# First three rotation sums on VectorE, ones of later stacks copied by SyncE, and a new order of all steps

**Profiler page.** How to read it: one execution, slowest core, us unless ns; L and a number is a source line. 1 busy time by engine, 2 the same in 40 slices (tenths; PEclk the granted TensorE clock), 3 DMA queues, 4 the chain that set the end, 5 groups by cost and what they waited for, 6 DMA issues and landing times.

```text
span 178.6 us, 3622 instructions; the slowest of 8 cores (175.5 to 178.6 us)
## 1 busy us (share of the span) xinstructions
PE 164.3 (92%) x1218; PEld 112.6 (63%) x1219; DVE 111.9 (63%) x285; ACT 89.7 (50%) x182; POOL 102.7 (57%) x129
## 2 busy tenths in 40 slices
...
GB/s 100 255 345 322 297 265 22 28 31 164 72 176 64 0 2 0 0 4 0 205 308 262 252 187 119 135 102 136 137 135 151 151 98 0 4 0 4 0 1 117
DMA packets 8449, 20.76 MB, mean 116 GB/s; under 512 B 2032, under 2 KB 2160, under 8 KB 8048
## 3 DMA queue, kind: packets, MB, share of 16 engines
...
## 4 chain that ended last, share of the span: by engine, by line
PE 52%; DMA 14%; DVE 12%; issue 9%; POOL 4%; ACT 4%; SPq 3%; DVEq 0%; ACTq 0%
PE ps L1046 24%; PE ps L1142 10%; DMA probs<-wv 10%; PE ps L1168 7%; PE ps L1114 6%; DMA raw_end<-wo 4%; DVE rec L933 2%; DVE max_parts L904 2%; POOL w_hl L555 2%; PE ps L1054 2%; PE ps L1185 2%; DVE junk L912 1%; POOL slots L561 1%; SPq L461 1%; ACT slots L760 1%
## 5 line engine op out<-in xcount | busy, mean ns | idle before, releaser
L760 ACT ACTIVATE probs<-ps 128x384 f32<-128x384 f32 (+3 forms) x57 | 26.9, 523 | 14.5 <-PE ps L1142 11.9
L1046 PE MATMUL ps<-xT,w_hl 128*128 128x512 f32 (+1 forms) x120 | 30.8, 408 | 0.3 <-DVE slots L876 0.3
L1142 PE MATMUL ps<-stack 104*128 104x128 f32 (+6 forms) x112 | 28.0, 348 | 0.6 <-ACT probs L760 0.4
L1046 PEld LDWEIGHTS ps<-xT,w_hl 128*128 128x128 f32 x120 | 22.8, 195 | 5.7 <-issue 1.6
L912 DVE CUSTOM_DVE_ANT_0 junk<-ps,max_mask 128x128 bf16<-128x128 f32 (+3 forms) x32 | 14.0, 488 | 16.5 <-PE ps L1114 16.5
L1046 PE MATMUL ps<-w_hl,xT 128*128 128x512 f32 x96 | 23.8, 396 | 0.1
L1142 PEld LDWEIGHTS ps<-stack 104*128 104x128 f32 x112 | 17.2, 188 | 9.8 <-ACT probs L760 5.0
L1114 PE MATMUL ps<-k_high,q_diag 64*128 64x512 f32 (+3 forms) x96 | 18.8, 418 | 2.8 <-DVE maxes L912 1.2
L1046 PEld LDWEIGHTS ps<-w_hl,xT 128*128 128x128 f32 x96 | 17.5, 188 | 5.1 <-issue 1.3
L598 POOL TENSOR_SCALAR_AFFINE_SELECT probs<-probs 128x256 f32<-128x256 f32 x18 | 8.1, 452 | 21.9 <-ACT probs L760 21.7
L904 DVE TENSOR_REDUCE max_parts<-ps 128x2 f32<-128x1024 f32 x16 | 19.5, 1222 | 1.1 <-PE ps L1114 1.1
...
## 6 DMA issues: line engine op xcount, KB each, us to landing
...
```

The costliest lines, as they stand in the source:

```text
L760: nc.scalar.activation(dst, src, ACT.Exp, scale=SCALE).then_inc(exp_done, 1)
L1046: done = mm(out_ap, stationary(a), moving(b), start=first and p == 0, stop=last_of_group and p == 2)
L1142: last = mm(bank[:, at:at + cols], stack_of(g)[0:SROWS, pair, j * P:(j + 1) * P], stack_of(g)[0:SROWS, pair, S + 2 * OWN * j:], start=at = ...
```

**Starting point.**

- time before, median of 3 runs: 184.44 us (181.97 to 185.11)
- time of the profiled execution: 180.33 us
- its span, slowest core (all cores 175.5 to 178.6): 178.6 us
- TensorE busy: 164.3 us, 92%
- VectorE busy: 111.9 us, 63%
- GpSimd busy: 102.7 us, 57%
- ScalarE busy: 89.7 us, 50%
- filler products of `idle` (L1054), 78: 11.8 us
- one maximum of `reduce` with its mask (L912), mean of 32: 488 ns
- one sum of `add` (L561), mean of 12: 1298 ns
- chain that ended last: TensorE, DMA, VectorE: 52%, 14%, 12%

**Task.**

```python
def _L0_attn_ref(x, wq, wk, wv, wo):          # x: (2, 1024, 512), 32 heads of 16
    q, k, v = ((x @ w).reshape(b, s, H, HD) for w in (wq, wk, wv))
    q, k = _apply_rotary(q, cos, sin), _apply_rotary(k, cos, sin)
    scores = jnp.einsum('bqhd,bkhd->bhqk', q, k) * scale      # causal mask
    probs = jax.nn.softmax(scores, axis=-1)
    return jnp.einsum('bhqk,bkhd->bqhd', probs, v).reshape(b, s, d) @ wo

x = x + _L0_attn_ref(_layernorm(x), wq, wk, wv, wo)
# router: softmax over 8 experts, top 2, their weights normalised
# lora = sum over the two of weight * (xn @ A_e.T) @ B_e.T * 2.0
x = x + (xn @ W_base.T + b_base + lora)       # xn = _layernorm(x)
```

**Patch.** Three `add` steps (K 0 0, Q 0 0, K 0 1) go from GpSimd to VectorE. GpSimd writes the ones of stack 0 only; SyncE copies them into stacks 1 and 2 by a transfer ahead of the first load of each, and the steps for it on GpSimd go. The whole plan has a new order, with 41 `idle` fillers instead of 78, and the order of three shared banks changes. In the diff the plan is cut.

```diff
--- before.py
+++ after.py
@@ -39,7 +39,7 @@
 W_ORDER = (("V", 0), ("V", 1), ("V", 2), ("V", 3), ("Q", 0), ("K", 0), ("K", 3), ("Q", 1), ("Q", 2), ("Q", 3), ("K", 1), ("K", 2))
 MORE_BANKS_FROM = 5
 SETS = 3
-ADD_ON_DVE = ()
+ADD_ON_DVE = (("K", 0, 0), ("Q", 0, 0), ("K", 0, 1))
 SMALL_TILES = 2
 THETA = 10000.0
 EPS = 1e-5
@@ -89,72 +89,71 @@
 
 
 PLAN = """
...
-    T_low 7; K 0 0 3; Q 0 0 0; mult K 0 0; W V 0; K 0 1 0; W V 1; W_low V 0; swap K 0 0; Q 0 0 1; W V 2; K 0 1 1; W V 3; add K 0 0;
-    Q 0 0 2; W K 2; K 1 0 0; W K 3; W_low V 1; high K 0 0; Q 0 0 3; W Q 2; K 0 1 2; mult Q 0 0; low K 0 0; W Q 3; K 0 1 3; K 1 0 1;
-    swap Q 0 0; W_low V 2; K 1 0 2; mult K 0 1; add Q 0 0; K 1 0 3; swap K 0 1; V 0 0; W_low V 3; high Q 0 0; mult K 1 0; V 0 1;
-    diag 0 0; load 0 1; V 0 2; add K 0 1; swap K 1 0; own 1; V 0 3; V 1 0; own 0; add K 1 0; V 1 1; diag 0 1; V 1 2; low Q 0 0; V 1 3;
-    high K 0 1; high K 1 0; M 0 0 0; load 0 0; low K 0 1; M 0 1 0; reduce 0 0 0; copy_V 0; reduce 1 0 0; reduce 0 1 0; M 0 2 0;
...
-    reduce 0 7 1; add Q 3 0; V 4 0; mult K 3 1; V 4 1; high Q 3 0; V 4 2; swap K 3 1; low Q 3 0; rows 0; reduce 1 7 1; V 4 3;
-    negate 0; V 5 0; add K 3 1; copy_V 4; V 5 1; fill 0; rows 1; high K 3 1; V 5 2; negate 1; V 5 3; low K 3 1; V 6 0; copy_V 5;
-    S 0 0; V 7 0; exp 0 0; fill 1; V 7 1; V 7 2; S 0 1; S 0 2; exp 0 1; V 6 1; exp 0 2; V 6 2; S 0 3; S 0 4; exp 0 3; V 6 3; exp 0 4;
-    mask 0 0; V 7 3; copy_V 6; S 0 5; end_load 0; copy_V 7; S 0 6; M 1 0 0; M 1 1 0; end_load 2; exp 0 5; reduce 2 0 0; PV 0 0;
-    reduce 3 0 0; exp 0 6; end_load 3; reduce 2 1 0; S 0 7; reduce 3 1 0; end_load 4; S 0 8; exp 0 7; end_load 5; M 1 2 0; exp 0 8;
-    mask 0 1; S 0 9; reduce 2 2 0; M 1 3 0; exp 0 9; reduce 3 2 0; S 0 10; mask 0 2; reduce 2 3 0; S 1 0; load 2 1; PV 0 1;
...
-    PV 4 1; idle 1; load 7 0; exp 4 10; mask 4 2; reduce 6 6 0; att_high 1 0 2; mask 4 3; PV 4 2; att_low 1 0 2; PV 4 3; reduce 7 6 0;
-    reduce 6 6 1; M 3 7 0; idle 6; O 4 0 2; reduce 7 6 1; load 7 3; reduce 6 7 0; M 3 7 1; idle 12; late_ones; load 6 3; reduce 7 7 0;
-    reduce 6 7 1; reduce 7 7 1; load 6 2; rows 6; negate 6; WO 0 0 2; idle 7; fill 6; load 6 0; rows 7; S 5 0; negate 7; load 6 1;
...
-    stats3 0; WO 3 1 2; idle 6; xn 0; rstd3 0; x1 1; XT 0; idle 13; stats3 1; XT_high 0; xn 1; rstd3 1; XT_low 0; XT 1; idle 2;
-    route 0; idle 4; XT_high 1; XT_low 1; BASE 0 0; idle 3; top_two 0; route 1; weigh 0; mix 0; BASE 0 1; top_two 1; HT 0; BASE 0 2;
-    HT_high 0; BASE 0 3; HT_low 0; weigh 1; BASE 1 0; mix 1; B 0; HT 1; y 0; BASE 1 1; HT_high 1; BASE 1 2; HT_low 1; BASE 1 3; B 1;
...
+    W_low Q 1; K 0 1 0; swap K 0 0; Q 0 0 1; W V 0; add K 0 0; Q 0 0 2; W V 1; W_low V 0; Q 0 0 3; W V 2; K 0 1 1; mult Q 0 0;
+    high K 0 0; W_low V 1; K 0 1 2; W V 3; K 0 1 3; W K 2; low K 0 0; K 1 0 0; mult K 0 1; W K 3; K 1 0 1; W_low V 2; swap Q 0 0;
+    K 1 0 2; W Q 2; add Q 0 0; K 1 0 3; W_low V 3; W Q 3; V 0 0; V 0 1; mult K 1 0; W_low K 2; high Q 0 0; V 0 2; diag 0 1; load 0 1;
+    swap K 0 1; V 0 3; W_low K 3; own 0; add K 0 1; V 1 0; diag 0 0; low Q 0 0; V 1 1; M 0 0 0; high K 0 1; M 0 1 0; reduce 0 0 0;
+    V 1 2; reduce 1 0 0; own 1; low K 0 1; reduce 0 1 0; V 1 3; reduce 1 1 0; copy_V 0; M 0 2 0; W_low Q 2; M 0 3 0; copy_V 1;
...
+    add K 2 1; V 3 0; reduce 1 6 1; V 3 1; low K 2 0; V 3 2; V 3 3; low Q 2 0; mult K 3 0; copy_V 3; M 0 7 0; M 0 7 1; diag 1 1;
+    swap K 3 0; Q 3 0 0; high K 2 1; reduce 0 7 0; Q 3 0 1; diag 2 1; low K 2 1; Q 3 0 2; reduce 1 7 0; reduce 0 7 1; diag 1 0;
+    Q 3 0 3; add K 3 0; reduce 1 7 1; K 3 1 0; mult Q 3 0; K 3 1 1; K 3 1 2; K 3 1 3; mult K 3 1; M 1 0 0; M 1 1 0; V 4 0; V 4 1;
+    reduce 2 0 0; reduce 3 0 0; rows 0; reduce 2 1 0; V 4 2; negate 0; reduce 3 1 0; fill 0; V 4 3; swap Q 3 0; copy_V 4; M 1 2 0;
+    M 1 3 0; reduce 2 2 0; high K 3 0; rows 1; V 5 0; reduce 3 2 0; negate 1; low K 3 0; reduce 2 3 0; V 5 1; swap K 3 1; V 5 2;
+    add Q 3 0; reduce 3 3 0; S 0 0; S 0 1; exp 0 0; V 5 3; high Q 3 0; V 6 0; copy_V 5; low Q 3 0; V 6 1; exp 0 1; S 0 2; V 6 2;
...
+    reduce 6 6 1; negate 5; mask 4 1; WT 7; reduce 7 6 1; M 3 7 0; idle 2; fill 5; load 7 2; WT 8; reduce 6 7 0; M 3 7 1; WT 9;
+    PV 4 1; load 6 2; mask 4 2; exp 4 10; reduce 7 7 0; reduce 6 7 1; PV 4 2; mask 4 3; reduce 7 7 1; load 6 0; WT_low 5; PV 4 3;
+    rows 6; divide 1 0 2; S 5 0; S 5 1; exp 5 0; S 5 2; S 5 3; exp 5 1; S 5 4; negate 6; load 6 1; S 5 5; O 4 0 2; WO 0 0 2; fill 6;
...
+    WO 3 0 1; idle 9; x1 0; att_high 3 1 2; att_low 3 1 2; stats3 0; WO 3 1 2; idle 13; x1 1; rstd3 0; xn 0; stats3 1; XT 0; idle 7;
+    XT_high 0; xn 1; rstd3 1; XT_low 0; XT 1; route 0; XT_high 1; XT_low 1; BASE 0 0; top_two 0; BASE 1 0; BASE 1 1; weigh 0; mix 0;
+    route 1; HT 0; top_two 1; BASE 0 1; BASE 0 2; weigh 1; HT_high 0; BASE 0 3; HT_low 0; mix 1; B 0; HT 1; y 0; BASE 1 2; HT_high 1;
+    BASE 1 3; HT_low 1; B 1; y 1
 """
 
 
 
-SHARED_BANKS = "2 3 6 7 6 7 6 7 6 7 6 7 6 7 6 7 6 7 7 6 6 7 6 6 6 6 6 6"
+SHARED_BANKS = "2 3 6 7 6 7 6 7 6 7 6 7 6 7 6 7 6 7 6 7 6 7 6 6 6 6 6 6"
 
 
 def make_plan():
@@ -319,6 +318,7 @@
         diag_ready = [sem(f"diag_ready{k}") for k in range(PAIRS)]
         high_ready, low_ready = sem("high_ready"), sem("low_ready")
         v_ready, v_copied = sem("v_ready"), sem("v_copied")
+        ones_loaded = [sem(f"ones_loaded{s}") for s in range(STACKS)]
         stack_loaded = [sem(f"stack_loaded{s}") for s in range(STACKS + 1)]
         max_filled, max_read = sem("max_filled"), sem("max_read")
         rows_filled, rows_read, rows_in = sem("rows_filled"), sem("rows_read"), sem("rows_in")
@@ -484,6 +484,10 @@
                 slot_free(sp, g)
                 if g == 1:
                     sp.wait_ge(weight_low, len(weight_pieces))
+                if s and part == 0 and g == STACK.index(s):
+                    sp.wait_ge(stack_ones, 1)
+                    ones = stack[SROWS - NB:SROWS, 0, :, 0:S]
+                    sp.dma_start(stack_of(g)[SROWS - NB:SROWS, :, 0:S].bitcast(F32), ones.bitcast(F32)).then_inc(ones_loaded[s - 1], 16)
 
                 def load(third, pair, cols, src):
                     dst = stack_of(g)[2 * HD * third:2 * HD * (third + 1), pair, cols]
@@ -531,12 +535,9 @@
 
         @block.gpsimd
         def _(pool):
-            def ones_in_stack(s):
-                nc.gpsimd.memset(stack[SROWS - NB:SROWS, s, :, 0:S].bitcast(F32), 1.0).then_inc(stack_ones, 1)
-
             nc.gpsimd.memset(mhalf, -0.5).then_inc(half_ready, 1)
             pool.wait_ge(half_ready, 1)
-            ones_in_stack(0)
+            nc.gpsimd.memset(stack[SROWS - NB:SROWS, 0, :, 0:S].bitcast(F32), 1.0).then_inc(stack_ones, 1)
             pool.wait_ge(stack_ones, 1)
 
             def rstd_of(k):
@@ -557,6 +558,8 @@
             def add_rotated(kind, d, c):
                 r = turn_of[kind, d, c]
                 pool.wait_ge(swapped, r + 1)
+                if ADD_ON_DVE:
+                    pool.wait_ge(rotated, len(ADD_ON_DVE))
                 mine = slots[:, r % SETS]
                 nc.gpsimd.tensor_tensor(mine[:, 0], mine[:, 0], mine[:, 2], ALU.add).then_inc(rotated, 1)
 
@@ -570,9 +573,6 @@
             def set_ones():
 
                 pool.wait_ge(weight_low, len(weight_pieces))
-                previous_done("ones")
-                ones_in_stack(1)
-                pool.wait_ge(stack_ones, 2)
                 pool.wait_ge(tp_ready, NB)
                 ones = v_all[:, :, :, HD:2 * HD]
                 nc.gpsimd.memset(ones.rearrange("p j h d -> p (j h) d"), 1.0).then_inc(v_ones, 1)
@@ -580,13 +580,6 @@
                 pool.wait_ge(consts_loaded, 16)
                 nc.gpsimd.tensor_scalar(ones[:, 0], ones[:, 0], not_pad, 1.0, ALU.mult, ALU.mult).then_inc(v_ones, 1)
 
-            def ones_in_late_stack():
-                slot_free(pool, STACK.index(LATE))
-                pool.wait_ge(stack_ones, LATE)
-                previous_done("late ones")
-                nc.gpsimd.memset(late_stack[SROWS - NB:SROWS, :, 0:S].bitcast(F32), 1.0).then_inc(stack_ones, 1)
-                pool.wait_ge(stack_ones, LATE + 1)
-
             def mask_later(g, b):
 
                 pool.wait_ge(exp_done, max(score_turn[g, u] for u in range(NU) if UNITS[u][0] == b) + 1)
@@ -601,7 +594,7 @@
             def previous_done(*step):
 
                 before = plan[:plan.index(step)]
-                name, *rest = [s for s in before if s[0] in ("W low", "low", "mask", "fill", "WT low", "late ones", "ones") or s[0] == "rstd" or
+                name, *rest = [s for s in before if s[0] in ("W low", "low", "mask", "fill", "WT low", "ones") or s[0] == "rstd" or
                                (s[0] == "add" and s[1:] not in ADD_ON_DVE) or (s[0] == "att low" and s[1] < KT - 1)][-1]
                 rest = tuple(rest)
                 if name == "W low":
@@ -618,8 +611,6 @@
                     pool.wait_ge(end_low, rest[0] + 1)
                 elif name == "att low":
```

(78 more changed lines are left out.)

8 lines of the change are left out of this document (added).

**Effect.** Slower: a run takes 1.2% more time than it did.

The new kernel is slower: 185.63 us (182.6 to 190.49, 20 runs) against 182.82 us for the kernel before in the same comparisons (180.44 to 190.53, 20 runs). The ratio is 1.0125, 95% interval 1.0084 to 1.0165. The ratio leaves disturbed executions out, the profiled one among them, so it isn't the quotient of the two medians; the nine of the new kernel that it keeps (182.6 to 185.31 us) have mean core clocks of 0.905 to 0.981 too. The profiled execution took 185.7 us.

The account below looks back on a forecast made before the run. TensorE was taken to set the time, so only closed gaps, fillers or low clock would pay: 184.4 - 2.1 - 2.5 - 0.5 = 179.3 us, forecast as 180.0 since single gaps rarely close whole; range 176.5 to 183.8 us.

Parts of the forecast that it names:

- the second place: 91.5 to 134.5 us: maxima of head groups 2 and 3 move into VectorE's slack, fillers fall 41 to 12; 2.5 us gain.
- the warning: Middle: late step holds an engine, fewer fillers, second low clock of 3.3 us; about 185 us; slower by over 2%: 0.09.
- the first place: 34 to 41 us: three sums leaving GpSimd close TensorE's gap, 1.3 us, and half the later clock loss; 2.1 us together.
- The tail: End of kernel: two base products ahead of the first mixed transposition instead of one, some fillers go; 0.5 us gain.

**Why the prediction was wrong.**

I forecast 180.0 us (176.5 to 183.8) from 184.4; measured were 185.63 from 182.82, a loss of 1.25%.

**The main cause.** The new order puts two end transfers of 256 KB each (b_stack and the bias, which only the feed-forward part needs) into SyncE's queue, one just ahead of the twelve copies for head group 3 and one among them. These copies may start when the last score of group 1 is done, and the first score of group 3 needs them all. TensorE's own work between the two scores is hardly less than before, 10.3 us instead of 10.5, but the time from the one to the other was 10.5 to 10.9 us before and is now 12.4 to 13.3. So TensorE waits 2.11 to 3.06 us on every core, where it waited at most 0.38, and behind that wait its granted clock is 0.5, the lower of its two levels (1.2 instead of 2.4 GHz), for about 7 us on three cores, 10 us on two and 27 to 31 us on three, by the mean clocks of 5 us stretches behind the wait. With 22 fillers in this wait the ratio to the kernel before fell from 1.0125 to 0.9964 (0.9918 to 1.001), 2.9 us; on core 5 the score started at the same moment to 0.18 us and the span was 2.9 us shorter, so 2.7 us of it are clock. With the two transfers alone moved out of the way the wait fell to 1.10 us at most and the ratio to 0.9882 (0.9819 to 0.9944), 4.4 us better than the new kernel: wait and clock together are more than the whole loss of 2.3 us. The Trainium skill, TensorE: Matmul & The Clock Gate, section "What's actually happening", says that a gate sets the clock by how busy the array has recently been. For this wait the traces agree: the fall came behind idle time and went away when fillers took its place.

**The step that failed: the second place.** The forecast was that TensorE saves time in the middle, from the scores to the first output product. I counted 2.5 us of gain between 91.5 and 134.5 us, because eight maxima move into VectorE's slack and the fillers fall from 41 to 12, and I took scores and exponentials as the only thing that must still fit. What the runs showed in its place is the wait of 2.11 to 3.06 us and the half clock behind it. The maxima did move ahead: on core 7 VectorE is busy 27.8 us instead of 36.9 there, though 3.3 of these 9.1 us only because work comes later. But the freed time met a limit that I had not looked at: the copies for a group can't start before the group two earlier is done with the stack, take 7.7 to 8.4 us to issue with nothing between them, 8.4 to 9.9 us in the new order, and 2 to 3 us to land. The kernel before had no room left there: its copies and the 10.5 us of TensorE's work ended within 0.38 us of each other. SyncE's queue between these two scores, which I left out of the sum, shows it.

**The warning that I priced too low.** The way to a slower kernel that I named was a late step that holds an engine, with too few fillers, a second stretch of low clock in the middle worth 3.3 us, and 185 us. The late step came, the copies of group 3, and the clock cost 2.7 us on the core where the fillers isolate it. The missing fillers were not the cause: between the last score of group 1 and the first of group 3 the order before had three and the new one has four. Nor were the gains of the first place lost, as the warning had it. That its 185 us lie near the measured 185.63 is luck: counted from 184.4 us they are a loss of 0.6 us, and the measured loss is 2.3. I took the stretch as unlikely and left it out of the sum, and the range ended at 183.8 us.

**The first place: right in effect, wrong in the cause.** I said that the three sums on VectorE close most of the gap ahead of the first maximum product, behind GpSimd's queue, and bring 2.1 us. In the new kernel the gap is 0.76 to 0.81 us on five cores and at most 0.20 on three, where it was 1.00 to 1.21 us, and the clock from 41 to 74 us is 1.00 on all cores, where it was 0.95 to 0.97 on four. But with the sums and ones alone, in the old order, the gap stayed at 1.18 to 1.33 us, the clock was 0.95 or 0.96 on four cores, and the median was 183.5 us against 182.41. GpSimd's two sums of 2.57 us in the kernel before were not what held TensorE: two copies of own tokens on ScalarE, 2.01 and 2.03 us, stand between the two diagonals there (34.27 to 38.21 us on core 2), and the new order leaves one of them. The sums alone don't bring the gain; whether the new order would bring it without them no run shows.

**The tail: right, but too small.** From the first transposition of the normalised tokens (161.24 us before, 162.38 after, core 5) to the last product takes 13.5 us before and 12.1 after. Counted from the last output product ahead of it, since the new order puts more fillers before that transposition, it takes 14.4 and 13.5 us: 0.8 us of gain where I counted 0.5.

**What the order is worth.** With the two transfers moved, two cores had a clock of 1.000 and spans of 173.1 and 172.2 us; in the profiled execution before, the one core at 1.000 took 175.5 us. That is 2.4 to 3.3 us, against 5.1 us that I had added up from single gaps, and only a rough size, as cores at full clock took 174.0 to 178.8 us in other executions of the kernel before. What stays open is the second loss of clock near 126 us. With fillers in three short gaps four of eight cores still had it, behind no wait of TensorE, and without these fillers two of eight were free of it; the ratios 0.9882 and 0.9831 aren't apart by their intervals.
